# Spectral mixing as VectorE products and TensorE sums of shifted ones, with a table of pixel rows stored 16 at a time

**Profiler page.** The page is one execution under the profiler, slowest core; times in us unless marked ns, Lnnn a source line. Parts: engine busy times, 40 slices in busy tenths (PEclk is TensorE's granted clock), DMA queues, the critical chain, the costliest instruction groups (busy, mean ns, idle before and its releaser), DMA issues.

```text
span 20809.2 us, 291951 instructions
## 1 busy us (share of the span) xinstructions
PE 9452.2 (45%) x44598; PEld 7034.6 (34%) x44598; DVE 9906.8 (48%) x17140; ACT 2134.6 (10%) x6659; POOL 15221.6 (73%) x16132
## 2 busy tenths in 40 slices
PE   8455434554346543464334643346434564322222
PEld 8344223442235322353223522235223442211111
DVE  2444544445444554445544455444544445444444
ACT  1011100111001110111101110011110111000000
POOL 0577777777777777777777777777777777777777
PEclk9555555555555555555555555555555555555555
DMA  8455342543326433363333633345343453421111
GB/s 165 115 85 91 96 96 71 88 92 96 94 69 92 92 97 90 69 94 93 96 85 74 95 93 97 80 78 93 94 98 75 82 92 96 96 47 41 42 41 40
DMA packets 2191711, 1779.47 MB, mean 86 GB/s; under 512 B 1432080, under 2 KB 1563152, under 8 KB 2189968
## 3 DMA queue, kind: packets, MB, share of 16 engines
q1 hardware_dynamic: 1469072, 961.39, 22.3%
q0 software_dynamic: 516096, 529.51, 13.9%
q10 hardware_dynamic: 204800, 272.73, 3.9%
HBM read 1359.58 MB, written 402.65 MB: 85 GB/s over the span
## 4 chain that ended last, share of the span: by engine, by line
POOL 70%; issue 23%; PE 2%; ACTq 2%; DVE 1%; POOLq 1%; DMA 1%; ACT 0%; DVEq 0%; SPq 0%
POOL rows L522 70%; PE ps_b L573 1%; ACTq L374 1%; ACTq L379 1%; PE ps_b L551 1%; DMA xd<-x 0%; POOLq L171 0%; DVE prod L962 0%; DVE prod L956 0%; DVE score L960 0%; POOLq L178 0%; PE ps_b L611 0%; PE ps_b L633 0%; DVE x1o L827 0%; DMA rows<-x_rows,idx 0%
## 5 line engine op out<-in xcount | busy, mean ns | idle before, releaser
L522 POOL DMA_INDIRECT rows<-x_rows,idx x16128 | 15221.4, 944 | 5570.9 <-issue 4917.3
L689 PE MATMUL ps_y<-cst,ysum 128*65 128x128 f32 x4096 | 1113.3, 426 | 8410.9 <-DVE xg L972 8392.4
L956 DVE TENSOR_TENSOR prod<-rows,ps_a 128x1040 f32<-128x1040 f32 x1024 | 1267.2, 1237 | 7501.2 <-DMA rows<-x_rows,idx 4417.7
L689 PEld LDWEIGHTS ps_y<-cst,ysum 128*65 128x65 f32 x4096 | 736.1, 220 | 10096.5 <-issue 10096.5
L696 PE MATMUL ps_y<-yT,wv 65*64 65x512 f32 x2048 | 1991.3, 1076 | 2518.3 <-ACT yT L1036 2517.4
L668 PE MATMUL ps_qo<-wqo,xg 65*128 65x73 f32 x8192 | 2156.7, 444 | 9.9 <-ACT wqo L1036 6.3
L668 PEld LDWEIGHTS ps_qo<-wqo,xg 65*128 65x128 f32 x8192 | 1997.8, 328 | 181.8 <-issue 150.6
L966 DVE TENSOR_REDUCE ysum<-prod 128x260 f32<-128x1040 f32 x1024 | 1974.0, 1928 | 106.0 <-DVE prod L962 0.5
L573 PE MATMUL ps_b<-xds,wm 128*64 128x2 f32 x16384 | 1844.1, 249 | 0.3
L573 PEld LDWEIGHTS ps_b<-xds,wm 128*64 128x64 f32 x16384 | 1823.2, 203 | 49.7 <-issue 49.7
L962 DVE TENSOR_TENSOR prod<-rows,ps_a 128x1040 f32<-128x1040 f32 x1024 | 1267.1, 1237 | 400.9 <-ACT ps_a L1169 400.9
(11 more groups left out here) (101 smaller groups left out, 6493.5 us busy)
## 6 DMA issues: line engine op xcount, KB each, us to landing
xa<-in_x SPq DMA_DIRECT2D x512, 512.0 KB
wm<-in_L_conv_weights SPq DMA_DIRECT2D x256, 1024.0 KB
rows<-x_rows SPq DMA_DIRECT2D x16384, 0.2 KB
rows<-x_rows ACTq DMA_DIRECT2D x16384, 0.2 KB
rows<-x_rows,idx POOLq DMA_INDIRECT x16128
x<-x1o ACTq DMA_DIRECT2D x256, 512.0 KB
xg<-x SPq DMA_DIRECT2D x1024, 128.0 KB
xd<-x SPq DMA_DIRECT2D x256, 512.0 KB
```

The lines of the kernel that those rows point to most:

```text
L522: nc.gpsimd.indirect_dma_start(out=rows[:, v, k, 0:C], out_offset=None, in_=tab[par], in_offset=bass.IndirectOffsetOnAxis(ap=idx[:, u % RR ...
L689: last = nc.tensor.transpose(ps_y[0:CA, P * j:P * (j + 1)], ysum[:, j, :], ident)
L956: v_.tensor_tensor(prod[:, :, :].rearrange("p (j r) c -> p j r c", j=J), rows[:, v, :, :].rearrange("p (j r) c -> p j r c", j=J), q_px, op ...
```

**Old kernel.**

| | before |
|---|---|
| time, median of 3 | 20812.0 us (20811.99 to 20812.62) |
| the profiled execution: its own time | 20811.1 us |
| its span in the profile | 20809.2 us |
| busy: GpSimd (POOL) | 15221.6 us (73%) |
| busy: VectorE (DVE) | 9906.8 us (48%) |
| busy: TensorE products (PE) | 9452.2 us (45%) |
| busy: ScalarE (ACT) | 2134.6 us (10%) |
| chain that ended last, by engine | POOL 70%, issue 23%, PE 2% |
| DMA packets (under 512 B) | 2191711 (1432080), 1779.47 MB |
| mean granted clock of TensorE | 0.513 |

**Task.**

```python
x = x + _L0_conv_ref(_gn(x), weights1, weights2)      # layer 0: spectral convolution
x = x + _L1_conv_ref(_gn(x), Wq, bq, Wk, bk, Wv, bv, Wo, bo)   # layer 1: sampled attention

# layer 0: the DCT keeps 2 x 32 modes in height and 32 in width
x_dct = _dct1_2d(x)
low  = jnp.einsum('bixy,ioxy->boxy', x_dct[:, :, :32, :32],  weights1)
high = jnp.einsum('bixy,ioxy->boxy', x_dct[:, :, -32:, :32], weights2)
...
return _dct1_2d(out_full)

# layer 1: each pixel reads R = 4 pixels at positions that depend on the data
flat = (ry * W + rx).reshape(B, 1, R * H * W)
Kg = jnp.take_along_axis(K.reshape(B, C, H * W), flat, axis=2)
Vg = jnp.take_along_axis(V.reshape(B, C, H * W), flat, axis=2)
attn = sigmoid(einsum('bchw,bcrhw->brhw', Q, Kg) * scale)
out = einsum('brhw,bcrhw->bchw', attn, Vg)
```

**Change tried.** Stage b is rewritten. The column DCT of all 32 rows of modes is done in four steps of eight rows and stays in one PSUM bank, one half of the modes (16 rows in height) at a time. The weights are loaded in 32 units of 1 MB (four output channels, one half of the modes; runs of 2 KB instead of 256 B). VectorE multiplies a unit in place with the spectrum in PSUM; TensorE sums each of its four output channels over the input channels with a stationary matrix of shifted ones, 512 columns at a time, and adds all 64 output channels up in one bank. The units come in slots 2 to 15 and 18 to 31, two units in each of slots 2, 3, 18 and 19. After the last slot, the modes are turned onto the partitions in eight steps of four transpositions and one ScalarE copy. In stage d, each partition holds 16 neighbouring pixels instead of four times 4, and stores them in one run of 4 KB instead of four of 1 KB; the table itself stays as it was.

```diff
+def units_of(s):
+
+    m, t = divmod(s, SEG // 2)
+    first = SEG // 2 * m
+    if t < 2:
+        return ()
+    return (first + 2 * (t - 2), first + 2 * (t - 2) + 1) if t < 4 else (first + t,)
+
+
+def loads_of(s):
+
+    early = {0: (0, 1), 1: (2, 3), 2: (), 3: (4, 5), 4: (6,), 5: (7,),
+             16: (18,), 17: (19,), 18: (), 19: (20, 21), 20: (22,), 21: (23,)}
+    return early[s] if s in early else (s + 2,) if s + 2 < SEG else ()
...
-        tab_v = [t.rearrange("(g p j) c -> g p (j c)", p=P, j=J) for t in tab]
+        tab_v = [t.rearrange("(s p k) c -> s p (k c)", p=P, k=PK) for t in tab]
...
-        T1s = sb("T1s", [P, 2, 2, C])
-        wm = sb("wm", [P, 2, C, 2 * MODES])
-        xds = sb("xds", [P, 2, MODES, 2])
-        ofs = sb("ofs", [C, 2, MODES])
+        wm = sb("wm", [P, RW, 4, GP])
+        ofs = sb("ofs", [P, MODES * MODES])
...
-            def load_mixing(n, s, u):
-
-                if u % 2 == 0:
-                    at_least(sp, mixed, SEG * n + s - 2)
+            def load_mixing(n, s):
+
+                for k in loads_of(s):
+                    m, o = k // (SEG // 2), 4 * (k % (SEG // 2))
+                    used = value(sp, SEG * n + k - RW + 1)
+                    lead(sp)
+                    at_least(sp, mixed, used)
                     for half in range(2):
-                        sp.dma_start(wm[C * half:C * (half + 1), u // 2 % 2, :, :],
-                                     w_modes[half][:, :, bass.ds(MODES * s, 2 * MODES)]).then_inc(wm_loaded[u // 2 % 2], 16)
+                        sp.dma_start(wm[C * half:C * (half + 1), k % RW, :, :],
+                                     w_modes[half][:, o:o + 4, GP * m:GP * (m + 1)]).then_inc(wm_loaded[k % RW], 16)
...
-            def coldct(n, s, u):
-                k = SEG * n + s
-                pe.wait_ge(t1_staged, k + 1)
-                at_least(pe, xds_ready, 2 * k)
-                for half in range(2):
-                    for v in range(2):
-                        last = mm_(ps_b[0][C * half:C * (half + 1), 0:MODES], T1s[:, v, half, :], Dc[:, v, :],
-                                   start=(v == 0), stop=(v == 1))
+            def coldct(n, t):
+                if t == 0:
+                    ready, kept = value(pe, 2 * (n + 1)), value(pe, SEG * (n + 1))
+                    lead(pe)
+                    pe.wait_ge(t1_written, kept)
+                    pe.wait_ge(t1_adjusted, ready)
+                if t % 2 == 0:
+                    spread = value(pe, SEG * n + SEG // 2 * (t // 2))
+                    lead(pe)
+                    at_least(pe, wm_scaled, spread)
+                at_least(pe, xds_ready, STEPS * n + t)
+                for i in range(MODES // STEPS):
+                    kh = MODES // STEPS * t + i
+                    for half in range(2):
+                        for v in range(2):
+                            a = GP // 2 * (t % 2) + MODES * i
+                            last = mm_(ps_b[0][C * half:C * (half + 1), a:a + MODES],
+                                       T1[:, v, MODES * half + kh, :], Dc[:, v, :], start=(v == 0), stop=(v == 1))
                 last.then_inc(coldct_done, 1)
 
-            def mix(n, s, u):
-                k = SEG * n + s
-                scaled, loaded = value(pe, 2 * (k + 1)), value(pe, 32 * (SEG // 4 * n + uses(s, u, 4)))
-                kept = value(pe, k)
+            def mix(n, k):
+                scaled = value(pe, SEG * n + k + 1)
                 lead(pe)
-                pe.wait_ge(xds_ready, scaled)
-                pe.wait_ge(wm_loaded[u // 2 % 2], loaded)
-                at_least(pe, ofs_ready, kept)
-                for kw in range(MODES):
-                    last = mm_(ps_b[1][0:C, 2 * kw:2 * kw + 2], wm[:, u // 2 % 2, :, MODES * (u % 2) + kw],
-                               xds[:, u % 2, kw, :], start=True, stop=True)
+                pe.wait_ge(wm_scaled, scaled)
+                m = k // (SEG // 2)
+                for i in range(4):
+                    o = 4 * (k % (SEG // 2)) + i
+                    last = mm_(ps_b[1 + m][:, :], summing[:, C - 1 - o:3 * C - 1 - o], wm[:, k % RW, i, :],
+                               start=(o == 0), stop=(o == C - 1))
                 last.then_inc(mixed, 1)
 
-            def modes_to_partitions(n, s):
-                kept, left = value(pe, SEG * n + s + 1), value(pe, SEG * n + s)
+            def modes_to_partitions(n):
+                kept = value(pe, 2 * (n + 1))
                 lead(pe)
                 pe.wait_ge(ofs_ready, kept)
-                at_least(pe, v_written, left)
-                for half in range(2):
-                    last = nc.tensor.transpose(ps_b[2][0:MODES, C * half:C * (half + 1)], ofs[:, half, :], ident[0:C, 0:C])
-                last.then_inc(of_transposed, 1)
-
-            def stage_b(n, s, u):
-
-                if not is_end(s):
-                    coldct(n, s, u)
-                if reached(s, 2):
-                    modes_to_partitions(n, s - 2)
-                if reached(s, 1):
-                    mix(n, s - 1, (u - 1) % TURN)
-                if is_end(s):
-                    modes_to_partitions(n, SEG - 1)
+                for g in range(VG):
+                    left = value(pe, VG * n + g - 2)
+                    if g >= 3:
+                        lead(pe)
+                        pe.wait_ge(v_written, left)
+                    for i in range(MODES // VG):
+                        kh = MODES // VG * g + i
+                        last = nc.tensor.transpose(ps_b[g % 3][0:MODES, P * i:P * (i + 1)],
+                                                   ofs[:, MODES * kh:MODES * (kh + 1)], ident)
+                    last.then_inc(of_transposed, 1)
+
+            def stage_b(n, s):
+
+                if s % (SEG // 2) < 2:
+                    coldct(n, 2 * (s // (SEG // 2)) + s % (SEG // 2))
+                for k in units_of(s):
+                    mix(n, k)
...
-                    for i in range(2):
-                        px = xd[0:C, u % 2, 2 * half + i, :].rearrange("c (p j) -> c j p", j=J)
-                        for j in range(J):
-                            at = C * (J * i + j)
-                            last = nc.tensor.transpose(ps_b[half][:, at:at + C], px[:, j, :], ident[0:C, 0:C])
+                    px = xd[0:C, u % 2, :, :].rearrange("c g f -> c (g f)").rearrange("c (p k) -> c k p", k=PK)
+                    for i in range(PK // 2):
+                        last = nc.tensor.transpose(ps_b[half][:, C * i:C * (i + 1)], px[:, PK // 2 * half + i, :], ident[0:C, 0:C])
...
-            def scale_spectrum(n, s, u):
-                k = SEG * n + s
-                dve.wait_ge(coldct_done, k + 1)
-                at_least(dve, mixed, k - 1)
-                for half in range(2):
-                    h = slice(C * half, C * (half + 1))
-                    v_.tensor_scalar(xds[h, u % 2, :, half], ps_b[0][h, 0:MODES], rstd[h, 0:1], None, op0=ALU.mult)\
-                        .then_inc(xds_ready, 1)
+            def scale_spectrum(n, t):
+                dve.wait_ge(coldct_done, STEPS * n + t + 1)
+                half = ps_b[0][:, GP // 2 * (t % 2):GP // 2 * (t % 2 + 1)]
+                v_.tensor_scalar(half, half, rstd[:, 0:1], None, op0=ALU.mult).then_inc(xds_ready, 1)
+
+            def scale_weights(n, k):
+                dve.wait_ge(xds_ready, STEPS * n + 2 * (k // (SEG // 2)) + 2)
+                dve.wait_ge(wm_loaded[k % RW], 32 * (SEG // RW * n + k // RW + 1))
+                v_.tensor_tensor(wm[:, k % RW, :, :], wm[:, k % RW, :, :], ps_b[0][:, :].unsqueeze(1).broadcast_to([P, 4, GP]),
+                                 op=ALU.mult).then_inc(wm_scaled, 1)
+
+            def stage_b(n, s):
+                if s % (SEG // 2) < 2:
+                    scale_spectrum(n, 2 * (s // (SEG // 2)) + s % (SEG // 2))
+                for k in units_of(s):
+                    scale_weights(n, k)
...
-            def keep_mixed(n, s):
-                k = SEG * n + s
-                act.wait_ge(mixed, k + 1)
-                at_least(act, of_transposed, k)
-                copy(ofs[:, :, :], ps_b[1][0:C, 0:2 * MODES].rearrange("o (m h) -> o h m", h=2)).then_inc(ofs_ready, 1)
-
-            def keep_modes(n, s):
-                act.wait_ge(of_transposed, SEG * n + s + 1)
-                copy(V[:, :, :, bass.ds(s, 1)].rearrange("m o h k -> m h (o k)"),
-                     ps_b[2][0:MODES, 0:P].rearrange("m (h o) -> m h o", h=2)).then_inc(v_written, 1)
-
-            def stage_b(n, s, u, rows_piece=None):
-                if not is_end(s):
-                    stage_rows(n, s)
-                if rows_piece:
-                    rows_piece(0)
-                if reached(s, 2):
-                    keep_modes(n, s - 2)
-                if rows_piece:
-                    rows_piece(1)
-                    rows_piece(2)
-                if reached(s, 1):
-                    keep_mixed(n, s - 1)
-                if is_end(s):
```

(103 more changed lines are left out.)

**Outcome.** New time over old: 0.9946, so faster.

The kernel after takes 20699.89 us (median of 5 runs, 20695.19 to 20701.65) against 20812.0 us (20811.53 to 20812.62): ratio 0.9946, 95% interval [0.9934, 0.9957]. The profiled execution of after spans 20696.4 us, that of before 20809.2 us: 112.8 us less.

The account below looks back on a forecast made before the run. GpSimd's gathers were taken to bound the kernel, so only the prologue pays: stage b gains 123 us, stage d 20 us, stage c loses 15 us; 20812 - 128 = 20684 us, range 20635 to 20765.

Parts of the forecast that it names:

- GpSimd's pace: In the batches: 16127 gathers at 1.248 us each take some 20.13 ms, so the change pays only in the prologue.
- No stall from doubled slots: In the batches: a two-unit slot's 16 records take 12 us at half clock, GpSimd's slot 20 us; no stall expected.
- The strongest way to another outcome: Doubled slots and lumped transpositions delay indices some 25 us in seven batches; with half clock, 20900 us; slower by over 0.2%: 0.06.
- What held the old stage b: Prologue stage b, some 280 us: 2048 TensorE records without idle time before them, DMA 0.95 busy at only 119 GB/s.
- The mis-sized term: Prologue stage b: weights, TensorE's records and VectorE's products together taken as 120 us.
- a rate of up to 360 GB/s: Prologue stage b: 33.5 MB of weights in 2 KB runs, at stage c's rate, take 93 us at least.
- TensorE's part: Prologue stage b: 256 records of 512 columns take 95 us at full clock, 142 us at 0.67, 190 us at 0.5.
- The column DCT with its scaling: Prologue stage b: column DCT, 20 us of the forecast 157 us.
- From the last record of the mixing to stage c: End of prologue stage b: transpositions, 12 us of the forecast 157 us.
- latency before the first product: Prologue stage b: latencies, 5 us of the forecast 157 us.
- Stage d, 20 us forecast: Prologue stage d: bound by DMA at 251 GB/s; 4 KB stores may give 20 us.
- Stage c, a loss of 15 us forecast: Prologue stage c: may start at a lower clock and lose 15 us.

**Why the prediction was right.**

**The main cause.** The gathers of GpSimd set the time, and after the first of them they wait for others for 2.7 us in all; the change brings the first of them 113.9 us forward (from 653.6 to 539.7 us), by shortening stage b of the prologue from 287 to 174 us. Forecast were 20684 us; 20699.89 us were measured. The forecast counted 280 us less 157 us for stage b, 20 us of gain in stage d and 15 us of loss in stage c, 128 us together.

**GpSimd's pace.** That it would not change was right: from the first gather to the end pass 20155.6 us before and 20156.7 us after, though in the stretch of a batch that holds stage b VectorE has 60 us more to do (344 instead of 284 us) and TensorE 91 us less (337 instead of 428 us).

**No stall from doubled slots.** The strongest way to another outcome was that the slots with two units, and the transpositions in one lump after stage b, would delay the indices of the next gathers by 25 us in each of seven batches. It did not come: GpSimd's waits after the first sum to 2.7 us. That was right.

**What held the old stage b.** The forecast named TensorE (no idle time before its products) and DMA (share 0.95) there, without saying which. Only TensorE's chain did: with its weights in 16 KB runs, and the DMA share down from 0.95 to 0.57, the old kernel still took 653.5 us to the first gather. That chain was the small products (230.6 us) and the column DCT, for which TensorE was busy for 20.8 us and waited 26.2 us more for ScalarE's copies; the forecast did not name that wait. The rewritten stage b, still fed with 256 B runs, brought the first gather to 583.2 us; the 2 KB runs brought the other 43.5 us. The high share in the old kernel was a load that was slow but just fast enough; with the new products, such runs reached 165 GB/s and VectorE waited 111 us for them.

**The mis-sized term: the mixing, forecast at 120 us.** It took 146.4 us: from the start of TensorE's first new product (136.5 us) to the end of its last (290.6 us) pass 154.1 us, and 7.7 us of them are the second half of the column DCT. The forecast took a rate of up to 360 GB/s for the weights from stage c, where loads to 128 partitions and stores share it. Measured were 219 GB/s, 4.8 us for a unit of 1 MB. What the forecast left out is that each load of weights goes to 64 partitions only: with the same bytes and as many loads on the same queue, but to 128 partitions, a unit came about every 3.4 us and the first gather started at 506.5 us. With 8 KB runs to 64 partitions the unit stayed at 4.78 us. The Trainium skill, "SBUF — State Buffer", section "Door 1: The DMA port swizzle", says that a transfer to partitions 0 to 63 reaches 8 of the 16 DMA ports, at 27.2 GB/s each; by that rule it would be 218 GB/s, and the trace agrees with 219 GB/s. The Trainium skill, "DMA: Bandwidth & Descriptors", section "Rules for kernel authors", advises against two transfers to disjoint halves of the partitions, because they serialize; here two such streams from two queues reached 246 to 261 GB/s against 219 GB/s from one queue, so they overlap in part.

TensorE's part was too small as well, but did not bind: eight records took 3.67 us at the full clock, or 3.55 us each time when they followed one another without a gap, so 256 of them take 114 to 117 us; 95 us were forecast.

**The smaller terms of stage b.** The column DCT with its scaling took 16.1 us, 8.4 us for the first half (125.7 us to VectorE's first product at 134.1 us) and 7.7 us for the second; 20 us were forecast. From the last record of the mixing to stage c passed 9.0 us (290.6 to 299.65), 12 us forecast; 2.4 us of latency before the first product, 5 us forecast.

**Stage d, 20 us forecast.** Wrong. It moves 259 GB/s after and 251 GB/s before, and takes 140 instead of 141 us. With the old table alone put back the first gather starts at 539.3 us, and stage d takes 141.9 us, within the 136.0 to 142.8 us of the runs with the new table. The step that failed is to take the 1 KB stores for what bound it. What holds stage d at 260 GB/s was not tried; its loads go to 64 partitions there as well.

**Stage c, a loss of 15 us forecast.** Wrong the other way: it did start at a granted clock of 0.50 (1.2 GHz) where the kernel before had 1.00 (2.4 GHz) in its first full window of 20 us, and 0.64 against 0.81 over its middle 80 us, and it took 100 us in both. The lower clock cost nothing that shows. Over those 80 us TensorE is busy for 75 us and DMA moves 335 to 347 GB/s in both kernels; which of them holds the stage was not tried.

**How close, and how much of it was luck.** The forecast gain was 128 us, the measured one 112 us. Stage b gained 113 us instead of 123 us: the new one was 17 us longer than the forecast 157 us, but the old one was 287 us and not 280 us. Stages d and c gained 1 us together instead of 5 us, and that is luck, since 20 us of gain and 15 us of loss were both wrong and nearly cancelled. These are 10 and 4 of the 16 us; the last 2 us lie behind the first gather and between single runs.

**What to carry to other kernels.**

Where one engine, from its first instruction of the main work on, never waits for another, overlapped work can shorten the kernel only through what stands ahead of that start; ask of a change to overlapped work what it does to the first, unoverlapped round. A DMA share near 1 beside an engine without idle time does not say which of them binds: making the loads cheap and leaving the compute alone showed here that the loads did not bind, and longer runs were worth 43.5 us once the compute was fast. When a rate is carried from one stage to another, compare the number of partitions that each load reaches, and then the length of its runs.

**What the runs showed of the hardware that was not expected.**

- Loads to 64 partitions from one queue: 219 GB/s with runs of 2 KB and of 8 KB alike, 165 GB/s with runs of 256 B, and 246 to 261 GB/s from two queues. To 128 partitions from one queue a unit of 1 MB came about every 3.4 us instead of every 4.8 us, with TensorE setting the pace.
- With runs of 256 B the DMA share was 1.3 at 165 GB/s, with 2 KB 1.08 at 219 GB/s: the share tells how long packets are under way, not how many bytes they bring.
- In the batches, 640 us around stage b had a granted clock of 0.66 after and 0.50 before, although TensorE was busy for 337 us after and 428 us before; the stretch with few long products had the higher clock. The size of the products alone does not decide it: in the old prologue the same small products, with TensorE busy for 218 of 240 us, had 1.00. Since GpSimd sets the time in the batches, it changed nothing there.
- GpSimd's pace differed between the places of measurement: a gather took 944 ns on average in the kernel after and 946 ns in the run with 128 partitions; in sum its gathers were busy for 15222.1 and 15256.6 us. The 34.5 us between them are most of the 37.3 us by which the time after the first gather was longer there (20194.0 instead of 20156.7 us). The kernel before was 38 us slower at that place too, but has no trace from there; why the gathers were slower stays open.
